# Another order of the layers' calls on four engines, with the second norm of sequences 1 to 6 at other places

## The diff under test

The calls in the four lists `layers_pe`, `layers_act`, `layers_dve` and `layers_pool` stand in another order. No call is added or removed and none does other work; SP's list is the same. On ACT and POOL the loop over n is also cut at another point, so that calls that belonged to run n - 3 in a pass now read n - 1 or n. With the new order PE's lists of banks to wait for change, as they follow from the order. The calls of the second norm of sequences 1 to 6, and `prepare`, stand at other places.

PE, the parts of the list that the places below are from:

```diff
         def layers_pe(e):
             e.wait_ge(sg("idents"), 1)
             for n in range(NJ + 9):
-                turn_qk(e, n - 1, 2, 1, [("v_sin1", n - 1, 3), ("a_turned1", n - 1, 1)])
+                scores(e, n - 1, 0, [("a_pt", n - 2, 2), ("v_mask", n - 2, 3), ("a_o", n - 2, 1)])
+                turn_qk(e, n - 1, 2, 0, [("v_sin0", n - 1, 3), ("a_turned0", n - 1, 1)])
                 gates2(e, n - 3)
-                turn_qk(e, n - 1, 2, 0, [("v_sin0", n - 1, 3), ("a_turned0", n - 1, 1)])
+                project_rows(e, n, 0, 1, [("a_turned1", n - 1, 2), ("v_sin1", n - 1, 3)])
                 weigh(e, n - 2, 2, [("v_mask", n - 1, 0), ("a_pt", n - 2, 2), ("a_o", n - 2, 1)])
                 up(e, n - 3, 0, [("a_gelu", n - 3), ("a_y", n - 2, 1), ("a_v", n - 2, 3), ("v_xnf", n - 3), ("v_gated2", n - 4), ("v_gated0", n - 4)])
-                project_rows(e, n, 0, 1, [("a_turned1", n - 1, 2), ("v_sin1", n - 1, 3)])
-                up(e, n - 3, 2, [("v_gated0", n - 3), ("a_gelu", n - 3), ("a_y", n - 2, 1), ("a_v", n - 2, 3), ("v_xnf", n - 3), ("v_gated2", n - 4)])
+                up(e, n - 3, 1, [("a_gelu", n - 3), ("v_fin", n - 4), ("a_v", n - 2, 3), ("v_xnf", n - 3), ("v_gated1", n - 4)])
+                turn_p(e, n - 2, 3, [("a_o", n - 2, 2), ("v_mask", n - 1, 0), ("a_pt", n - 2, 2)])
+                project_out(e, n - 2, 2, [("v_gated0", n - 3), ("a_gelu", n - 3), ("a_y", n - 2, 1), ("a_v", n - 2, 3), ("v_xnf", n - 3), ("v_gated2", n - 4)])
...
+                turn_qk(e, n, 0, 1, [("v_sin1", n, 1), ("a_turned1", n - 1, 3)])
...
-                turn_qk(e, n, 0, 1, [("v_sin1", n, 1), ("a_turned1", n - 1, 3)])
+                project_rows(e, n, 2, 1, [("a_turned1", n, 0), ("v_sin1", n, 1)])
+                variance(e, n - 2)
...
                 weigh(e, n - 1, 1, [("a_pt", n - 1, 1), ("a_o", n - 1, 0), ("v_mask", n - 1, 2)])
+                turn_qk(e, n, 1, 1, [("v_sin1", n, 2), ("a_turned1", n, 0)])
                 project_values(e, n - 1, 2, [("a_y", n - 1, 0), ("v_xnf", n - 2), ("a_v", n - 1, 1), ("v_gated2", n - 3), ("v_gated0", n - 3), ("a_gelu", n - 3)], [("v_xnf", n - 2), ("a_v", n - 1, 1), ("v_gated1", n - 3), ("a_gelu", n - 3), ("v_fin", n - 4)])
-                turn_qk(e, n, 1, 1, [("v_sin1", n, 2), ("a_turned1", n, 0)])
+                project_rows(e, n, 3, 1, [("a_turned1", n, 1), ("v_sin1", n, 2)])
                 scores(e, n - 1, 3, [("a_o", n - 1, 1), ("a_pt", n - 1, 1), ("v_mask", n - 1, 2)])
                 turn_qk(e, n, 1, 0, [("v_sin0", n, 2), ("a_turned0", n, 0)])
-                project_rows(e, n, 3, 1, [("a_turned1", n, 1), ("v_sin1", n, 2)])
...
                 project_values(e, n - 1, 3, [("a_v", n - 1, 2), ("a_y", n - 1, 0), ("v_xnf", n - 2), ("v_gated2", n - 3), ("v_gated0", n - 3), ("a_gelu", n - 3)], [("a_v", n - 1, 2), ("v_xnf", n - 2), ("v_gated1", n - 3), ("a_gelu", n - 3), ("v_fin", n - 4)])
+                turn_p(e, n - 1, 2, [("v_mask", n - 1, 3), ("a_o", n - 1, 1), ("a_pt", n - 1, 1)])
...
                 down(e, n - 3, [("a_v", n - 1, 3), ("v_xnf", n - 2), ("v_gated1", n - 3), ("a_gelu", n - 3), ("v_fin", n - 4)])
                 project_out(e, n - 1, 1, [("a_v", n - 1, 3), ("a_y", n - 1, 0), ("v_xnf", n - 2), ("v_gated2", n - 3), ("v_gated0", n - 3), ("a_gelu", n - 3)])
-                turn_p(e, n - 1, 2, [("v_mask", n - 1, 3), ("a_o", n - 1, 1), ("a_pt", n - 1, 1)])
+                turn_qk(e, n, 2, 1, [("v_sin1", n, 3), ("a_turned1", n, 1)])
                 gates01(e, n - 2, [("a_y", n - 1, 1), ("a_v", n - 1, 3), ("v_xnf", n - 2), ("v_gated2", n - 3), ("v_gated0", n - 3), ("a_gelu", n - 3)], [("v_fin", n - 3), ("a_v", n - 1, 3), ("v_xnf", n - 2), ("v_gated1", n - 3), ("a_gelu", n - 3)])
-                scores(e, n, 0, [("a_pt", n - 1, 2), ("v_mask", n - 1, 3), ("a_o", n - 1, 1)])
```

DVE, with `late_make_dve` and the calls around it:

```diff
             for n in range(NJ + 9):
-                add_start(e, n - 3)
-                gate(e, n - 3, 0)
-                gate(e, n - 3, 2)
+                maximum(e, n - 2, 3)
+                cosine(e, n - 1, 3, 1)
+                sum_squares(e, n - 1, 3, 1)
+                sine(e, n - 1, 3, 1)
+                cosine(e, n - 1, 3, 0)
+                finish(e, n - 4)
+                sine(e, n - 1, 3, 0)
+                sum_exp(e, n - 2, 3)
+                inverse_sum(e, n - 2, 3)
+                add_mask(e, n - 1, 0)
+                sum_squares(e, n - 1, 3, 0)
+                if n == 2:
+                    late_make_dve(e, 7)
+                maximum(e, n - 1, 0)
                 cosine(e, n, 0, 1)
                 if n == 1:
                     late_make_dve(e, 6)
...
+                sum_squares(e, n, 1, 0)
+                if n == 0:
+                    late_make_dve(e, 4)
                 add_attention(e, n - 2)
...
-                if n == 0:
-                    late_make_dve(e, 4)
                 sum_squares(e, n, 2, 0)
                 if n == 0:
                     late_make_dve(e, 5)
+                sum_exp(e, n - 1, 2)
...
-                if n == 1:
-                    late_make_dve(e, 7)
-                maximum(e, n, 0)
-                sum_exp(e, n - 1, 3)
-                inverse_sum(e, n - 1, 3)
```

POOL, with `prepare`, `late_make_pool` and the first calls:

```diff
@@ -2418,45 +2418,46 @@
             e.memset(V2_buf[0][:, 0], 0.0).then_inc(sg("v2_zero"), 1)
             e.memset(KT[:, :, 0:WIN], 0.0).then_inc(sg("idents"), 1)
             for n in range(NJ + 9):
-                if n >= 2 and (n - 2) % NSEQ == 6 and (n - 2) // NSEQ + 1 < DEPTH:
-                    prepare(e, (n - 2) // NSEQ + 1)
-                normalise(e, n - 3, 1, 1)
-                normalise(e, n - 3, 1, 0)
-                if n == 3:
+                if n % NSEQ == 6 and n // NSEQ + 1 < DEPTH:
+                    prepare(e, n // NSEQ + 1)
+                floor_sums(e, n - 1, 3)
+                subtract(e, n - 1, 0)
+                refine_root(e, n - 1, 3)
+                normalise(e, n - 1, 3, 1)
+                add_rope(e, n, 0, 1)
+                floor_sums(e, n, 0)
+                if n == 0:
                     late_make_pool(e, 1)
+                normalise(e, n - 1, 3, 0)
+                normalise_p(e, n - 1, 0)
+                refine_root(e, n, 0)
+                subtract(e, n - 1, 1)
+                normalise(e, n, 0, 1)
+                add_rope(e, n, 0, 0)
+                add_rope(e, n, 1, 1)
+                floor_sums(e, n, 1)
+                if n == 0:
                     late_make_pool(e, 2)
-                add_rope(e, n - 3, 2, 1)
-                floor_sums(e, n - 3, 2)
-                add_rope(e, n - 3, 2, 0)
-                subtract(e, n - 4, 3)
-                normalise_p(e, n - 4, 2)
...
+                floor_sums(e, n, 2)
+                if n == 0:
                     late_make_pool(e, 3)
...
-                normalise_p(e, n - 3, 1)
-                floor_sums(e, n - 2, 1)
-                add_rope(e, n - 2, 1, 1)
-                refine_root(e, n - 2, 1)
-                subtract(e, n - 3, 2)
```

More of the change, by code:

```diff
@@ L2297, in layers_dve @@
                     late_make_dve(e, 6)
+                add_start(e, n - 3)
+                gate(e, n - 3, 0)
+                sine(e, n, 0, 1)
+                gate(e, n - 3, 1)
                 sum_squares(e, n, 0, 1)
-                sine(e, n, 0, 1)
-                cosine(e, n, 0, 0)
-                add_mask(e, n - 1, 1)
-                maximum(e, n - 1, 1)
-                sine(e, n, 0, 0)
                 sum_exp(e, n - 1, 0)
@@ L2306, in layers_dve @@
                 sum_squares(e, n, 0, 0)
+                cosine(e, n, 0, 0)
+                add_mask(e, n - 1, 1)
+                sine(e, n, 0, 0)
+                maximum(e, n - 1, 1)
+                cosine(e, n, 1, 1)
+                sum_squares(e, n, 1, 1)
+                gate(e, n - 3, 2)
+                sine(e, n, 1, 1)
                 sum_exp(e, n - 1, 1)
-                cosine(e, n, 1, 1)
-                sine(e, n, 1, 1)
-                gate(e, n - 3, 1)
+                sum_squares(e, n, 1, 0)
+                if n == 0:
+                    late_make_dve(e, 4)
                 add_attention(e, n - 2)
@@ new lines, in layers_pool @@
+                normalise(e, n - 1, 3, 0)
[7 more added lines that the diff above has]
+                if n == 0:
+                    late_make_pool(e, 2)
+                normalise(e, n, 0, 0)
+                refine_root(e, n, 1)
+                normalise_p(e, n - 1, 1)
@@ new lines, in layers_pool @@
+                add_rope(e, n, 1, 0)
+                normalise(e, n, 1, 1)
+                subtract(e, n - 1, 2)
+                normalise(e, n, 1, 0)
+                floor_sums(e, n, 2)
+                if n == 0:
+                    late_make_pool(e, 3)
+                add_rope(e, n, 2, 1)
+                refine_root(e, n, 2)
+                normalise_p(e, n - 1, 2)
+                add_rope(e, n, 2, 0)
+                normalise(e, n, 2, 1)
+                subtract(e, n - 1, 3)
+                normalise(e, n, 2, 0)
```

137 lines of the change are left out of this document (51 added, 86 removed).

## What the kernel has to compute

```python
x = x + gated_delta_net(layernorm(x))          # first part of the run, not touched
x = x + layers(layernorm(x))                   # "the second norm" is this layernorm
# layers, six times:
q, k, v = split(shift_tokens(x) @ Wqkv[i])     # 16 heads of 64
q, k = l2norm(q) * q_scale[i], l2norm(k) * k_scale[i]
q, k = rotary(q, scale), rotary(k, 1 / scale)
sim = windowed(q @ k.T) * 8.0                  # windows of 32, each sees itself and the one before
x = softmax(sim) @ v @ Wo[i] + x
xn = layernorm(shift_tokens(x)) * g[i] + b[i]
x = (xn @ W1a + b1a) * gelu(xn @ W1g + b1g) @ W2[i] + b2[i] + x   # inner size 341
```

## The kernel as it stood

| | |
|---|---|
| median of 3 runs | 4912.56 us (4911.16 to 4913.23) |
| the profiled execution | 4920.57 us |
| its span (first to last instruction) | 4918.5 us |
| PE busy | 4697.9 us, 96% |
| weight loads (PEld, beside PE) | 3434.8 us, 70% |
| POOL busy | 3860.9 us, 78% |
| DVE busy | 3709.6 us, 75% |
| ACT busy | 3167.2 us, 64% |
| mean granted clock of TensorE | 0.981 of its full 2.4 GHz |

### Its profile

One profiled execution on the slowest core, in us unless ns is written; L12 is line 12 of the kernel. 1 busy time (PEld: TensorE's weight loads), 2 busy tenths in 40 slices (PEclk: granted clock), 3 DMA queues, 4 the chain that ended last, 5 costly groups with the idle time before them and its releaser, 6 DMA issues.

```text
span 4918.5 us, 226955 instructions
## 1 busy us (share of the span) xinstructions
PE 4697.9 (96%) x99180; PEld 3434.8 (70%) x99180; DVE 3709.6 (75%) x5109; ACT 3167.2 (64%) x4833; POOL 3860.9 (78%) x3744
## 2 busy tenths in 40 slices
PE   5999999999999869999999999999999999999997
PEld 3788888888888636666666666666666666666664
DVE  3677777777777468788787888878878887888884
ACT  3677777777777446666666666666666666666664
POOL 2677777777777488788888888888888888888883
PEclk6999999999999989999999999999999999999999
DMA  1000000000000102322232222322232223222222
GB/s 51 3 4 4 8 4 4 4 8 4 4 8 4 34 23 65 90 64 65 69 86 67 69 69 66 82 64 69 69 82 69 66 65 90 69 66 79 66 73 61
DMA packets 154831, 238.83 MB, mean 49 GB/s; under 512 B 42746, under 2 KB 53368, under 8 KB 152952
## 3 DMA queue, kind: packets, MB, share of 16 engines
q1 hardware_dynamic: 153848, 224.32, 17.4%
HBM read 24.96 MB, written 4.19 MB: 6 GB/s over the span
## 4 chain that ended last, share of the span: by engine, by line
PE 89%; DVE 3%; issue 3%; POOL 2%; ACT 1%; DVEq 0%; POOLq 0%; ACTq 0%
PE banks L170 74%; PE banks L174 15%; DVE arena L1213 1%; DVE arena L1197 1%; DVE arena L1248 0%; POOL arena L2397 0%; ACT arena L1008 0%; DVE arena L2252 0%; POOL arena L2358 0%; POOL arena L2367 0%; DVE arena L1256 0%; POOL arena L1448 0%; ACT arena L953 0%; DVE arena L1238 0%; ACT arena L1991 0%
## 5 line engine op out<-in xcount | busy, mean ns | idle before, releaser
L170 PE MATMUL banks<-arena 64*32 64x64 f32 (+7 forms) x92652 | 4017.9, 248 | 159.5 <-issue 42.6
L170 PEld LDWEIGHTS banks<-arena 64*64 64x64 f32 (+3 forms) x92652 | 2725.9, 132 | 1190.2 <-issue 803.8
L174 PE MATMUL banks<-arena 128*128 128x128 f32 x6528 | 894.6, 278 | 57.9 <-POOL arena L2397 32.2
L2367 POOL TENSOR_TENSOR arena<-arena 128x1024 f32<-128x1024 f32 x384 | 910.3, 2371 | 41.8 <-DVE arena L2193 41.6
L174 PEld LDWEIGHTS banks<-arena 128*128 128x128 f32 x6528 | 735.9, 141 | 289.4 <-issue 241.9
L2397 POOL TENSOR_TENSOR arena<-arena 128x1024 f32<-128x1024 f32 x384 | 728.0, 1911 | 11.4
L2184 DVE TENSOR_TENSOR arena<-banks,arena 128x1024 f32<-128x1024 f32 x384 | 468.1, 1219 | 103.1 <-ACT arena L1991 99.2
L2193 DVE TENSOR_TENSOR arena<-banks,arena 128x512 f32<-128x512 f32 x768 | 490.8, 680 | 1.1 <-POOL arena L2367 1.1
L1197 DVE SCALAR_TENSOR_TENSOR arena<-banks,arena 128x256 f32<-128x256 f32 x768 | 368.8, 480 | 152.2 <-ACT arena L962 115.5
L1448 POOL TENSOR_TENSOR arena<-arena 128x256 f32<-128x256 f32 x384 | 334.5, 875 | 189.1 <-DVE arena L1197 187.9
L2404 POOL TENSOR_TENSOR arena<-arena 128x1024 f32<-128x1024 f32 x192 | 368.0, 1917 | 140.7 <-DVE arena L2232 140.7
(11 more groups left out here) (133 smaller groups left out, 4759.8 us busy)
## 6 DMA issues: line engine op xcount, KB each, us to landing
arena<-arena SPq DMA_DIRECT2D x1152, 128.0 KB
arena<-arena SPq DMA_DIRECT2D x672, 64.0 KB
arena<-in_Wqkv SPq DMA_DIRECT2D x6, 1536.0 KB, 7.2
arena<-in_Wo SPq DMA_DIRECT2D x6, 512.0 KB
outT<-arena SPq DMA_DIRECT2D x4, 512.0 KB, 3.0
arena<-outT SPq DMA_DIRECT2D x8, 256.0 KB, 4.7
outT<-arena SPq DMA_DIRECT2D x8, 256.0 KB, 2.7
arena<-in_W SPq DMA_DIRECT2D x6, 341.0 KB
```

Of the source, the lines that this page charges most:

```text
L170: return e.matmul(o, lhsT, rhs, start=start, stop=stop, skip_group_check=True)
L174: return e.transpose(o, i, mat["ident"][0:n, 0:n])
L2367: e.tensor_tensor(T1, T1, T2[i], ALU.add).then_inc(sg(f"g_rope{i}"), 1)
```

## Timing with the edit

New time over old: 0.9946, so faster.

| | before | changed |
|---|---|---|
| median, runs of one chip | 4912.9 us (4 runs, 4911.16 to 4915.79) | 4886.26 us (4 runs, 4885.13 to 4893.77) |
| ratio | | 0.9946, 95% interval 0.9933 to 0.9958 |
| profiled execution, span | 4920.57, 4918.5 us | 4885.13, 4883.1 us |

The change makes the kernel 26.6 us faster; 4880 was predicted, 4858 to 4907 was the range. The two profiled executions lie 35.4 us apart, because that of before stood 8 us above its median.

The account below looks back on a forecast made before the run. TensorE (PE), busy 96% of the span, was taken to bound the kernel, so only idle time could go: 9 + 12 + 8 + 4 = 33 us less, from 4912.56 to 4880 us, range 4858 to 4907.

Parts of the forecast that it names:

- The prepare, moved: Making the next layer's tables on POOL ahead of block 3's sums removes five PE waits: 9 us won, between 0 and 9.6.
- The fill: While the layers start, POOL sets the pace; filling its gaps, less contention and an earlier `sum_exp` win 12 us, bounds 3 to 17.
- POOL's gaps: In the fill, `late_make_pool(1)` and `(2)` go into POOL's waits for ACT's `root`: 10.5 us can go, plus 1.5 of contention.
- I find some 4 us at `turn_qk` of block 3 instead: In the fill, `sum_exp` ahead of `late_make_dve(7)` ends a 5.0 us wait, but some 4 return later: 1 us won.
- The new steady state: In the layers' middle, no hand-off between engines comes late under the new order, so data costs PE 0 us.
- The issue waits: In the middle, more PE work between `scores` and `weigh` calls eases instruction shortage: 8 of 28.9 us won.
- the end: In the last runs, `up(1)` covers the wait for `gate(0)` and `turn_p` moves ahead of `down`: 4 us won, between 0 and 8.
- the falsifier that I named: A new row of PE's waits with 40 or 48 counts, meaning a steady-state call comes late, would prove the prediction wrong.
- (a): Issue waits stay because they come where instruction blocks end: 25 us less, 4888; chance 0.24.
- (b): The fill's gain is mostly taken back by DVE holding up q's cosines, no issue wait goes: 16 less, 4897; chance 0.14.
- (c): Issue waits double as instruction blocks fall out of step with the calls: 4917, no change; chance 0.08.
- (d): Copies of V2 come late for `weigh` 1 and hold PE up in every run: slower, 4938; chance 0.08.

Follow-up runs that it names:

- The three moves: Kernel before with the prepare, POOL's two norms in the fill, and `sum_exp` ahead of `late_make_dve(7)` moved, steady-state order unchanged: 4887.68 us, ratio 0.9948.
- the fastest version: Changed kernel, but POOL waits for `norm_x` before `normalise` of block 1's k: 4860.46 us, ratio 0.9893.
- the other bank: Changed kernel, but `project_out` of block 0 writes the second bank of its pair, so it needn't wait for `norm_x`: 4887.83 us, ratio 0.9936.
- the six kernels with the old order: Kernel before and five edits of it: prepare alone, POOL's fill alone, `sum_exp` alone, those three together, `norm_x` put behind `maximum`; edits measured 4887.68 to 4944.68 us.

## Afterwards

### Why the prediction held, and where it failed

**The prepare, moved: right.** 9 predicted, five waits of 9.6 us gone, 11.5 by time when done alone.

**The fill: right in idle time, wrong in its parts.** 12 predicted; PE's idle time fell by 12.4 us and the time by 10.3. POOL's gaps gave 8.4 alone, not 12, and `late_make_dve(7)` 6.4, not 1. The step that failed there is "I find some 4 us at `turn_qk` of block 3 instead": 2.1 came back of the 3.9, and 4.5 us came from the clock, which the prediction names and gives no term in its sum. The three moves gave 14.2 in the old order, so the new order takes 3.9 back. Of contention only the first sequence gained: line 551 takes 1.27 us in it and 1.60 and 1.59 in the other two.

**The new steady state: wrong.** "So data costs PE nothing in the steady state" failed by 0.52 us in each of 42 runs, 22 us. The prediction's list of prices has none for DVE's operations of `refine`. It priced the contention of DVE and POOL in the fill, where it helped, and not in `refine`, where the new order of POOL makes it worse: lines 2258 to 2267 took 3.75 us on average in the middle before (0.69 + 1.67 + 0.69 + 0.69) and take 4.56 now (0.69 + 0.93 + 2.24 + 0.69), 0.81 more, and `project_out` had some 0.35 us to spare on average (it began 0.40 us behind `norm_x`'s end, 0.05 where it waits for it) and 0.1 in the median run. The Trainium skill, SBUF — State Buffer, section Who interferes with whom, calls this an exclusive lock on a shared port pair. The ends of lines 2260 and 2262, 0.55 us behind POOL's, agree.

**The issue waits: right in sign, mis-sized.** 8 predicted, 22.2 less measured in the middle, 28.9 to 6.7. How much of this is the order's own is open: with no wait for `norm_x` beside them 13.8 are left in the fastest version and 24.8 with the other bank, while the six kernels with the old order have 22.0 (three moves) to 29.6 (before, 28.9 + 0.7).

These two errors cancel by luck: 8 - 0 was predicted for issue and data together, and in idle time it is 22.2 - 21.9. What else made the time come out is the stall of run 3 with the clock behind it, 6.6 us that no term of the sum has, and at the end 5.9 us instead of 4, where PE's waits for `gate` (line 2273) fell from 4.5 to 1.4 us. The end was not tried alone. So 4880 was met with a wrong sum inside, and the falsifier that I named did come up; it didn't decide, because what it cost was what the issue waits gave.

**The rivals.** (a), issue waits stay: refuted by the row, though the time, 4886, is nearly its 4888. (b), (c) and (d) did not come: the fill kept its gain, issue fell, and no row shows PE waiting for the copies of V2.

### What to carry to other kernels

When a new order puts other work of POOL beside DVE, price DVE's operations with two operands in SBUF once more from rows where that POOL work runs beside them; a slack of some 0.3 us does not survive one of them. An engine off the critical path may gain the whole kernel time by waiting: 2 us of idle POOL in each run was worth 31 us. A long wait of PE can cost more than its length: look at the granted clock behind it. And a total that comes out as forecast says little; cut both kernels where the same work is done, read the waits stage by stage, and try the parts alone.
